# Expert outputs added in DRAM into four copies of all tokens, in place of one row per token and choice

**Profiler page.** The page is one execution under the profiler, slowest core; times in us unless marked ns, Lnnn a source line. Parts: engine busy times, 40 slices in busy tenths (PEclk is TensorE's granted clock), DMA queues, the critical chain, the costliest instruction groups (busy, mean ns, idle before and its releaser), DMA issues. The chain is left out here.

```text
span 1494.3 us, 26911 instructions
## 1 busy us (share of the span) xinstructions
PE 1229.1 (82%) x8179; PEld 726.8 (49%) x8179; DVE 777.3 (52%) x2619; ACT 826.3 (55%) x1678; POOL 719.7 (48%) x798
## 2 busy tenths in 40 slices
PE   6999999999997659998999999975755229999950
PEld 4666767767765444332433343321211128888840
DVE  6675575575563673612551253353300518888848
ACT  5665465466462256797679768964545015554520
POOL 2775565566573134550553165045243345555545
PEclk9999999999999779999999999997769559999975
DMA  7985575575352310100110001032111965555547
GB/s 250 322 258 195 178 248 205 182 238 181 139 198 81 107 44 15 31 15 3 45 30 16 25 21 32 1 116 73 56 72 56 305 215 167 169 169 168 162 158 308
DMA packets 159446, 196.22 MB, mean 131 GB/s; under 512 B 13088, under 2 KB 146864, under 8 KB 159296
## 3 DMA queue, kind: packets, MB, share of 16 engines
q1 hardware_dynamic: 148544, 164.08, 33.7%
q0 software_dynamic: 10752, 30.26, 6.2%
HBM read 71.59 MB, written 122.70 MB: 130 GB/s over the span
## 5 line engine op out<-in xcount | busy, mean ns | idle before, releaser
L1345 ACT ACTIVATE xa_probs<-xa_banks 128x1024 f32<-128x1024 f32 (+1 forms) x416 | 403.9, 1045 | 164.6 <-PE xa_banks L1198 104.4
L327 POOL TENSOR_SCALAR sa_probs<-sa_probs,sa_recip 128x128 f32<-128x128 f32 (+3 forms) x256 | 274.9, 1087 | 176.9 <-DVE sa_recip L581 176.7
L1213 PE MATMUL xa_banks<-xa_probs,xa_v_one 128*17 128x512 f32 (+1 forms) x1664 | 228.9, 621 | 7.1 <-ACT xa_q_aug L1293 4.5
L460 ACT ACTIVATE sa_probs<-sa_probs,sa_neg_max 128x128 f32<-128x128 f32 (+3 forms) x256 | 141.9, 555 | 148.2 <-DVE sa_neg_max L518 148.1
L1198 PE MATMUL xa_banks<-xa_q_aug,xa_k_aug 32*128 32x512 f32 (+1 forms) x1664 | 160.3, 458 | 65.6 <-ACT xa_probs L1345 33.6
L1855 POOL DMA_INDIRECT parts<-mo_y,mo_dest x128 | 122.7, 959 | 106.1 <-DVE mo_dest L2082 98.1
L1198 PEld LDWEIGHTS xa_banks<-xa_q_aug,xa_k_aug 32*128 32x128 f32 (+1 forms) x1664 | 64.6, 187 | 166.1 <-ACT xa_probs L1345 109.1
L1911 PE MATMUL mo_banks<-mo_w_all,mo_xs_t 128*128 x512 | 135.4, 388 | 0.0
L518 DVE CUSTOM_DVE_ANT_0 sa_probs<-sa_ps,sa_toeplitz 128x128 f32<-128x128 f32 (+3 forms) x256 | 115.4, 487 | 38.2 <-PE sa_ps L390 35.4
L578 DVE COPY sa_pt<-sa_ptr 128x128 f32<-128x128 f32 (+3 forms) x128 | 62.8, 490 | 104.0 <-PE sa_ptr L401 103.9
L401 PE MATMUL sa_ptr<-sa_ident,sa_probs 128*128 128x128 f32 x640 | 94.5, 275 | 6.7 <-ACT sa_pt L483 3.5
(11 more groups left out here) (291 smaller groups left out, 2383.5 us busy)
## 6 DMA issues: line engine op xcount, KB each, us to landing
rows<-sa_blank SPq DMA_DIRECT2D x128, 548.0 KB, 3.7
mo_xs<-rows SPq DMA_DIRECT2D x128, 137.0 KB
parts<-sa_blank SPq DMA_DIRECT2D x96, 128.0 KB, 3.9
mo_w_all<-parts SPq DMA_DIRECT2D x16, 768.0 KB, 15.5
mo_w_all<-in_gate_up_t SPq DMA_DIRECT2D x4, 2048.0 KB
xa_raw<-in_ctx_t SPq DMA_DIRECT2D x24, 256.0 KB, 2.8
sa_toeplitz<-extended_bias SPq DMA_DIRECT2D x8, 512.0 KB, 7.6
mo_w_all<-in_down_t SPq DMA_DIRECT2D x4, 1024.0 KB
```

The costliest lines, as they stand in the source:

```text
L327: pool.tensor_scalar(probs[:, t % SLOTS, 0:w], probs[:, t % SLOTS, 0:w], recip[:, col:col + 1], None, ALU.mult).then_inc(probs_ready, 1)
L460: act.activation(probs[:, t % SLOTS, 0:w], probs[:, t % SLOTS, 0:w], ACT.Exp, bias=neg_max[:, i:i + 1], scale=-1.0, accum_out=sums[:, i:i ...
L1213: last = pe.matmul(banks[32 * i:32 * i + XD + 1, 6 + group % 2, :], v_one[b % 2][0:m, c, 4 * g + i, :], probs[0:m, (2 * j + i // 2) % RING ...
L1345: act.activation(probs[0:m, n % RING, :, :], banks[0:m, 2 * (n % 3):2 * (n % 3) + 2, :], ACT.Exp).then_inc(probs_ready, 1)
```

**Old kernel.**

| what | value |
|---|---|
| median of 3 runs | 1500.34 us (1498.37 to 1500.59) |
| profiled execution, own time | 1496.1 us |
| profiled execution, span | 1494.3 us |
| busy over the span: TensorE, VectorE, ScalarE, GpSimd | 82%, 52%, 55%, 48% |
| 1250 to 1350 us (tiles): TensorE, VectorE, GpSimd busy | 100.00, 83.31, 59.22 us |
| 1250 to 1350 us: granted TensorE clock, DMA share, rate | 1.00, 0.57, 169 GB/s |
| 1250 to 1350 us: share of the GpSimd-issued DMA queue | 27.0% for 8.08 MB |
| 1450 to 1494.3 us (sums): VectorE, GpSimd busy | 36.41, 23.58 us |
| loads of `parts`: count, size, median to landing | 16, 768.0 KB, 15.5 us |
| rate while these loads run, most slices | 407 to 435 GB/s |
| highest slice while 1 KB rows are cleared (75 to 112 us) | 384 GB/s |

**Task.**

```python
# x: 4 x 512 tokens of 256 numbers; here flattened to T = 2048 rows
logits = x @ classifier_weight.T                       # 40 experts
scores = softmax(logits)
topk_idx = top_k(scores + bias, 6)
w_full[token, expert] = 2.5 * scores                   # for the six chosen
out = x * w_full[:, 32:].sum(-1)                       # 8 experts pass x through
for e in range(32):                                    # 32 experts compute
    gate, up = split(x @ Wgu[e].T)                     # 128 each
    out += w_full[:, e] * ((silu(gate) * up) @ Wd[e].T)
result = x_before_norm + out
```

**Patch.** The scatters of the experts now add to DRAM (`compute_op=ALU.add`) instead of writing. `parts` becomes four copies of all 2048 tokens, each with 128 spare rows in front. Tile t adds to copy t % 4, so two scatters to one copy are four tiles apart, and the wait on `y_sent` that the `y` buffer already had keeps them in order. The destination of a row is now the token's number plus the offset of the copy, made by one instruction of VectorE as before. Each of the 16 final loads brings four rows of 1 KB per partition instead of six adjacent ones. VectorE sums all 16 token tiles with three additions each, and GpSimd sums none. In self attention 68 blocks of `parts` are cleared instead of 96.

```diff
+COPIES = 4
+COPY = P + B * T
 # self attention, SyncE
-                        if s < TILES * TOP_K:
-                            at = SPARE + s * P
-                            sp.dma_start(parts[at:at + P, :], blank[:, 0:D])...
+                        if s < COPIES * COPY // P:
+                            sp.dma_start(parts[s * P:(s + 1) * P, :], blank[:, 0:D])...
 # experts, SyncE
                 for i in range(Y_RING):
                     sp.wait_ge(y_sent[i], 16 * (N_TILES // Y_RING))
+                copies = parts.rearrange("(c n) d -> n c d", c=COPIES)
                 for t in range(TILES):
-                    at = SPARE + t * P * TOP_K
-                    sp.dma_start(w_all[:, t * TOP_K * D:(t + 1) * TOP_K * D],
-                                 parts[at:at + P * TOP_K, :].rearrange("(p k) d -> p (k d)", k=TOP_K)
-                                 ).then_inc(parts_in[t], 16)
+                    at = (t + 1) * P
+                    sp.dma_start(w_all[:, t * COPIES * D:(t + 1) * COPIES * D].rearrange("p (c d) -> p c d", c=COPIES),
+                                 copies[at:at + P]).then_inc(parts_in[t], 16)
 # experts, GpSimd
                     pool.indirect_dma_start(
                         out=parts, out_offset=bass.IndirectOffsetOnAxis(ap=dest[:, t:t + 1], axis=0),
-                        in_=y[t % Y_RING][:], in_offset=None).then_inc(y_sent[t % Y_RING], 16)
-                for t in SUMS_POOL:
-                    ... four additions, as on VectorE
+                        in_=y[t % Y_RING][:], in_offset=None, compute_op=ALU.add).then_inc(y_sent[t % Y_RING], 16)
 # experts, VectorE
-                    dve.tensor_tensor(dest[:, t:t + 1], own[:, t, 1:2], spare_at[:, t:t + 1], ALU.max
-                                      ).then_inc(own_ready, 1)
+                    copy = t % COPIES
+                    dve.scalar_tensor_tensor(out=dest[:, t:t + 1], in0=own[:, t, 1:2], scalar=float(copy * COPY),
+                                             in1=spare_at[:, copy:copy + 1], op0=ALU.add, op1=ALU.max
+                                             ).then_inc(own_ready, 1)
-                for t in SUMS_DVE:
+                for t in range(TILES):
                     dve.wait_ge(parts_in[t], 16)
-                    k = w_all[:, t * TOP_K * D:(t + 1) * TOP_K * D]
-                    chain.then_wait(dve.tensor_tensor(k[:, 0:3 * D], k[:, 0:3 * D], k[:, 3 * D:], ALU.add))
-                    chain.then_wait(dve.tensor_tensor(k[:, 0:D], k[:, 0:D], k[:, D:2 * D], ALU.add))
-                    chain.then_wait(dve.tensor_tensor(acc[:, t, :], acc[:, t, :], k[:, 2 * D:3 * D], ALU.add))
-                    dve.tensor_tensor(acc[:, t, :], acc[:, t, :], k[:, 0:D], ALU.add).then_inc(out_ready, 1)
+                    k = w_all[:, t * COPIES * D:(t + 1) * COPIES * D]
+                    chain.then_wait(dve.tensor_tensor(k[:, 0:2 * D], k[:, 0:2 * D], k[:, 2 * D:], ALU.add))
+                    chain.then_wait(dve.tensor_tensor(acc[:, t, :], acc[:, t, :], k[:, 0:D], ALU.add))
+                    dve.tensor_tensor(acc[:, t, :], acc[:, t, :], k[:, D:2 * D], ALU.add).then_inc(out_ready, 1)
```

More of the change, by code:

```diff
@@ L46 @@
 TRASH = IDLE + P
-SPARE = N_TILES * P
+COPIES = 4
+COPY = P + B * T
 ROW = D + 3 * TOP_K
@@ L290, in _ @@
                         clear_rows(CLEARED * s, CLEARED)
-                        if s < TILES * TOP_K:
-                            at = SPARE + s * P
-                            sp.dma_start(parts[at:at + P, :], blank[:, 0:D]).then_inc(filled, 16)
+                        if s < COPIES * COPY // P:
+                            sp.dma_start(parts[s * P:(s + 1) * P, :], blank[:, 0:D]).then_inc(filled, 16)
                     if s == 0:
@@ L309, in _ @@
                 sp.wait_ge(x1_out, 16 * B)
-                sp.wait_ge(filled, 16 * (STEPS * B + 1 + TILES * TOP_K))
+                sp.wait_ge(filled, 16 * (STEPS * B + 1 + COPIES * COPY // P))
             @block.gpsimd
@@ L1002, in route_consts @@
                     numbered(trash_at, [[P * TOP_K, ROUTED * TT], [P, TOP_K]], TRASH, 1)
-                    numbered(meta[:, :, 2, :], [[P * TOP_K, ROUTED * TT], [1, TOP_K]], SPARE, TOP_K)
+                    numbered(meta[:, :, 2, :], [[P, ROUTED * TT], [0, TOP_K]], P, 1)
                     pool.nop().then_inc(route_const, 1)
@@ L1655, in experts @@
     H_RING = 3
-    Y_RING = 4
+    Y_RING = COPIES
     AHEAD = 2
     LOADS = 4
-    SUMS_POOL = [t for t in range(TILES - 1) if t % 3 == 1]
-    SUMS_DVE = [t for t in range(TILES) if t not in SUMS_POOL]
     with ExitStack() as ctx:
@@ L1680, in experts @@
         tile_no = sb("tile_no", [P, 1])
-        spare_at = sb("spare_at", [P, N_TILES])
+        spare_at = sb("spare_at", [P, COPIES])
         full = sb("full", [P, E_ROUTED, TILES])
@@ L1768, in experts @@
         out_ready = sem("out_ready")
-        out_ready_pool = sem("out_ready_pool")
         out_done = sem("out_done")
@@ L1800, in _ @@
                     sp.wait_ge(y_sent[i], 16 * (N_TILES // Y_RING))
+                copies = parts.rearrange("(c n) d -> n c d", c=COPIES)
                 for t in range(TILES):
-                    at = SPARE + t * P * TOP_K
-                    sp.dma_start(w_all[:, t * TOP_K * D:(t + 1) * TOP_K * D],
-                                 parts[at:at + P * TOP_K, :].rearrange("(p k) d -> p (k d)", k=TOP_K)
-                                 ).then_inc(parts_in[t], 16)
+                    at = (t + 1) * P
+                    sp.dma_start(w_all[:, t * COPIES * D:(t + 1) * COPIES * D].rearrange("p (c d) -> p c d", c=COPIES),
+                                 copies[at:at + P]).then_inc(parts_in[t], 16)
                 out_v = out.rearrange("b (t p) d -> p (b t) d", p=P)
                 for b in range(B):
-                    sp.wait_ge(out_ready, sum(t < TT * (b + 1) for t in SUMS_DVE))
-                    sp.wait_ge(out_ready_pool, sum(t < TT * (b + 1) for t in SUMS_POOL))
+                    sp.wait_ge(out_ready, TT * (b + 1))
                     sp.dma_start(out_v[:, TT * b:TT * (b + 1), :], acc[:, TT * b:TT * (b + 1), :]).then_inc(out_done, 16)
@@ L1838, in _ @@
                 numbered(trash_at[:], [[P * TOP_K, TT], [P, TOP_K]], TRASH + TT * LAST * TOP_K * P, 1)
-                numbered(meta[:, :, 2, :], [[P * TOP_K, TT], [1, TOP_K]], SPARE + TT * LAST * P * TOP_K, TOP_K)
+                numbered(meta[:, :, 2, :], [[P, TT], [0, TOP_K]], P + TT * LAST * P, 1)
                 numbered(tile_no[:], [[0, 1]], 0, 1)
-                numbered(spare_at[:], [[P, N_TILES]], 0, 1)
+                numbered(spare_at[:], [[COPY, COPIES]], 0, 1)
                 numbered(full[:], [[0, E_ROUTED], [P, TILES]], 0, 0)
@@ L1856, in _ @@
                         out=parts, out_offset=bass.IndirectOffsetOnAxis(ap=dest[:, t:t + 1], axis=0),
-                        in_=y[t % Y_RING][:], in_offset=None).then_inc(y_sent[t % Y_RING], 16)
-                pool.wait_ge(zero_done, 1)
-                pool.wait_ge(acc_in, 16)
-                for t in SUMS_POOL:
-                    pool.wait_ge(parts_in[t], 16)
-                    k = w_all[:, t * TOP_K * D:(t + 1) * TOP_K * D]
[L1864 to L1867, removed]
+                        in_=y[t % Y_RING][:], in_offset=None, compute_op=ALU.add).then_inc(y_sent[t % Y_RING], 16)
             @block.tensor
@@ L2123, in decoder_layer @@
     rows = nc.dram_tensor("rows", (TRASH + TILES * TOP_K * P, ROW), F32).ap()
-    parts = nc.dram_tensor("parts", (SPARE + B * T * TOP_K, D), F32).ap()
+    parts = nc.dram_tensor("parts", (COPIES * COPY, D), F32).ap()
     self_attention(nc, x, wq, wk, wv, wo, bo, bias_rev, ext_scratch, x1, rows, parts)
```

**Predicted.** The prediction took TensorE's 1.62 us a tile to pace the loop and VectorE to limit the sums. A 12.5 us gain in the sums less 1.5 for the last scatter gave 11 us; it forecast 1489.5 us, range 1484 to 1530.

**After the run.** The kernel now needs 0.82% more time.

| | before | after |
|---|---|---|
| median | 1497.92 us, 10 runs | 1510.55 us, 10 runs |
| ratio, 95% interval | 1 | 1.0082 (1.006 to 1.0103) |
| profiled span | 1494.3 us | 1506.9 us |
| start of the first scatter | 1232.1 | 1234.0 |
| first scatter's start to the last one's | 212.9 us | 237.3 us |

The kernel became 0.8% slower. The last three lines divide the 12.6 us between the two profiles: 1.9 us ahead of the first scatter (over all runs of this document that start lies between 1226.3 and 1234.0 us, so this is no more than their spread), 24.4 us lost in the tile loop, and 13.7 us won from the last scatter to the end (1.9 + 24.4 - 13.7 = 12.6).

A forecast was written before the change was run, and what follows sets the result against it.

The forecast's parts named there:

- the slower way: Tile loop: landing over 5.2 us or GpSimd issue over 1.62 makes tiles 2.0 us, kernel 1538 us; slower had chance 0.32.
- The loop keeps its pace: Tile loop: adding scatters leave the pace at 1.62 us a tile; only the last scatter costs about 1.5 us.
- GpSimd idles 0.67 us of a tile: Tile loop: of a 1.62 us tile GpSimd spends 0.96 us on the scatter and idles 0.67.
- A landing may take 5.2 us before the order of the copies stalls anything: Tile loop: an adding scatter may land about 2.8 us later than 2.40, 5.2 in all, before anything stalls.
- The DMA engines stay below full: Tile loop: if adding doubles the scatter queue's 27% share, the DMA engines stand at 0.84, below full.
- The sums gain 12.5 us: Final sums: VectorE stays the limit and 16 tiles of 1.65 us take 26.4 us instead of 38.9.

**Why the prediction was wrong: the scatter's cost on GpSimd was kept at 0.96 us.**

The main cause of the measured 1.0082 is that an adding scatter occupies GpSimd for 1.56 us instead of 0.96. With the 0.30 us that pass between two scatters, GpSimd needs 1.86 us for a tile that costs TensorE 1.62, so from the first tile on GpSimd sets the pace: 126 of the 127 gaps between its scatters were 0.30 or 0.31 us. The 127 steps from the first scatter to the last take 237.3 us instead of 212.9: 24.4 us lost. That is less than 127 x 0.24 = 30 us, because the loop before was not as fast as 127 x 1.62 = 206 us either: six of its steps took 2.3 to 4.3 us, while after the change only one took over 2. The shorter tail, from the last scatter to the end, gives 13.7 back.

The forecast of 1489.5 us was 21 us under the measured 1510.55. The stated range, 1484 to 1530, took it in only because it left room for the slower way; that bears out neither the sum nor the mechanism behind it.

- *The loop keeps its pace.* This is the step that failed. The prediction asked whether the DMA of an adding scatter would land in time and whether the DMA engines would fill, and took the time of the instruction on GpSimd over from the writing scatter. With only the add taken out of the changed kernel (its sums then lack terms, the work is the same) the issue was 0.96 us again, the loop 211.2 us and the kernel 1478.46 us, 0.989 of the one before (0.9863 to 0.9917). With only the add put into the kernel before, the issue was 1.56 us, the loop 236.8 us and the ratio 1.0176 (1.0141 to 1.0212).
- *GpSimd idles 0.67 us of a tile.* It does, but only 0.37 of it could be used. Where GpSimd had scatters waiting, at the end of the loop before, they started 1.27 us apart for an issue of 0.96, and in all runs with the add 0.30 us stood between two of them. The lines were in the profile of the kernel before:

```profile
1443.73 0.96 POOL L1855 DMA_INDIRECT parts<-mo_y,mo_dest  x1 [0.30 <-issue]
1445.00 0.96 POOL L1855 DMA_INDIRECT parts<-mo_y,mo_dest  x1 [0.30 <-issue]
```

  So GpSimd could take 0.37 us more for each tile, and the add asked for 0.60.
- *A landing may take 5.2 us before the order of the copies stalls anything.* The landing did not set the pace. In the changed kernel the scatters on the chain of waits landed 3.8 to 5.4 us after their start, so up to about that bound and at times a little over it. VectorE's 33.9 us of waiting for them looks like a landing too slow for four buffers; with six buffers and six copies the wait was 32.1 us and the loop 236.8 us, and with as many rows, each half as wide, the wait was 45.1 us and the loop 236.8 us again. It was GpSimd that sent them late.
- *The DMA engines stay below full.* They did, at 0.92 against 0.84 forecast: the share of the scatters' queue more than doubled, from 27.0% to 61.7% of the window, while fewer tiles ran in it. It did not matter: with rows half as wide the share was 0.68 and the loop still 236.8 us.
- *The sums gain 12.5 us.* Right in mechanism and near in size: VectorE's adding fell from 38.9 to 24.4 us, a gain of 14.5, as a token tile took 1.52 us and not the 1.65 that the prediction had added up with gaps. The last scatter's landing cost 1.4 us more (2.40 to 3.84), where 1.5 was forecast, and the first addition came 0.8 us later after it was issued, so that 13.7 is left of the 14.5. The loads kept ahead of VectorE, as forecast.
- The way to a slower kernel that the prediction named, GpSimd taking over 1.62 us to issue, is nearly what happened, with a tile of 1.87 us instead of the 2.0 it priced. Its condition was still put too high: the issue itself was 1.56 us, below the bound, and only with the 0.30 us between two scatters above it. It was also held to be half as likely as the gain.

With the add on every second tile only, the mean issue is 1.28 us, 1.58 with the gap, and two tiles took 3.26 us; the kernel took 0.999 of the time before (0.9972 to 1.0007). With adding scatters of 64 rows instead of 128 the issue and gap were 1.70 us and the loop 217.0 us; with all 128 rows they were 1.86 us and the loop 237.3. The delay is therefore no sum of single delays but a threshold: nothing is lost until GpSimd's issue and gap together pass TensorE's tile.

By the Trainium skill, "DMA: Bandwidth & Descriptors", section "Rules for kernel authors", an accumulating DMA has to be issued from GpSimd, so its cost cannot be moved to SyncE; here all are issued from GpSimd, and no run tried another engine. The same section warns that an accumulate reads its destination and writes it later, and that one must wait for the earlier DMA's semaphore. No run here tried two at once: the changed kernel keeps scatters to one copy four tiles apart, and with six copies and six buffers, where they are six tiles apart, the loop took 236.8 us, so this wait costs the loop next to nothing.

**What to carry to other kernels.**

A DMA that gains an operation can be a different instruction for the engine that issues it, as here: before asking when it lands, ask what its issue costs, and compare issue plus the gap between back-to-back issues with the period of the loop. Read that gap where the queue is backed up, since idle time ahead of a waiting instruction is not all usable. When an engine waits for a buffer to come back, look whether the engine that sends it runs without a break; if it does, more buffers bring nothing, as six for four did here. In this kernel the four copies with their shorter loads and sums were worth 1.1% and the add cost 1.8%, and the time shows only the two together.

**What the runs showed of the hardware.**

- An indirect scatter of 128 rows of 1 KB takes GpSimd 0.96 us when it writes and 1.56 us when it adds. With 128 rows of 512 bytes the adding one also takes 1.56 us, and with 64 rows of 1 KB 1.40 us. Read as a straight line, that is 2.4 ns a row and 1.25 us that do not go by rows ((1559 - 1404) / 64 ns, and 1.56 - 128 x 0.0024); a line through two points, so an estimate. Between two scatters at least 0.30 us passed in every run.
- Adding changes how the rows are packed. The page before counts 10752 packets for the 224 indirect scatters of the kernel (96 that send `rows`, 128 that send `y`), 48 for each if all are alike. The page after counts 23040, so each of the 128 adding ones has 96 more, 144. With 64 rows the count was 14848, which by the same sum is 80 each. 128 x a + b = 144 and 64 x a + b = 80 give a = 1 packet a row and b = 16 others for a scatter; rows of 512 bytes gave 23040 too. A plain scatter of 128 rows then has 32 packets beside the 16, and the window of 1250 to 1350 us before does show 1971 packets of 2 to 8 KB for its 62 scatters, 32 each, where the window after shows none. The Trainium skill, "DMA: Bandwidth & Descriptors", section "SWDGE vs HWDGE vs iDMA", says that a packet preferably holds up to 4096 bytes; the plain scatters fill that size (128 KB in 32 packets are 4 KB each), and the adding ones, at 1 KB, stay well within it. Whether these packets are what makes the issue longer was not isolated: in half the rows the packets fell by 64 and the issue by only 0.16 us.
- An adding scatter also keeps the DMA engines longer: 27.0% of 100 us for 62 writing scatters is 0.44 us of all 16 engines each, 61.7% for 55 adding ones 1.12 us. The last one, with nothing behind it, landed 3.84 us after its start, against 2.40 us.
- Loads of four separate rows of 1 KB a partition ran at 380 to 390 GB/s in most slices, those of six adjacent rows at 407 to 435.
